# Expert 0's first products moved into the slot weights, high parts moved to GpSimd, two turn banks, and fillers in a softmax

## The chip, the cores and the metric

One Trainium2 chip, all 8 of its cores. Each core runs the same program on 4 of the 32 sequences. The metric is the device time of the slowest core in microseconds, a median of several runs. Nothing is exchanged between cores.

## The reference, cut to what matters

A small vision transformer with four layers. Each has its own attention and its own mixture of experts. The change touches the softmax of layer 2's attention and the soft mixture of layer 3:

```python
# layer 2's attention (in its ffn reference): 16 heads of width 16
q, k, v = (h @ Wq), (h @ Wk), (h @ Wv)
attn = softmax(q @ k.T / sqrt(16)); ctx = attn @ v; x = x + ctx @ Wo
# layer 3's soft mixture: E = 8 experts, S = 128 slots each, HID = 1024
logits = einsum('bnd,esd->bnes', xn, sn)
dispatch = softmax(logits, axis=1)                 # over the tokens
combine = softmax(logits.reshape(b, n, e * s), -1) # over all slots
slots = einsum('bnd,bnes->besd', xn, dispatch)
h = gelu(einsum('besd,edh->besh', slots, w1) + b1)
eo = einsum('besh,ehd->besd', h, w2) + b2
out = einsum('bmd,bnm->bnd', eo, combine)
```

## The kernel before, in words

A core holds T = 37 tokens of NSEQ = 4 sequences, 148 columns in all (COLS); a tile is two sequences, 74 rows. Activations stand turned in `m.xT` (two blocks of 128 features). PSUM `ps` has 8 banks of 512 words; `m.wide(bank, n)` views it as blocks of 256 words with 148 in use, two to a bank. Every engine has one stream of instructions in the order written, with semaphores between them; nothing is planned at run time.

**Softmax with 8 items.** `MaskedSoftmax` runs a software pipeline over items of four heads and one tile. `tensor_program` issues, for step i: the scores of i (bank i % 2), the turn of item i-2, the mix with the values of item i-3. VectorE finds the maximum and shifts, ScalarE exponentiates item i and copies the turned item i-2. Layer 1's attention (8 heads) has 4 items, layer 2's (16 heads) has 8. `keep_warm(n, bank)` issues n products of a zero tile that nobody reads; one is two records in the trace.

**Slot weights** (`slot_weights`). After the norm, 32 records at L2127 make the slot logits in banks 0 to 3; ScalarE copies them to `raw`, they are turned into banks 4 to 7 (L2135). Two softmaxes follow: `disp` over tokens, `comb` over slots. For the later products in rounded format each expert's dispatch weights are split into `parts`: a high part, written twice (ScalarE L2181, or GpSimd L2251 for experts 3, 5 and 7), and a low part, the difference (GpSimd L2255). TensorE turns the parts expert by expert (`turn_dispatch`, L2145) into bank e % 4; ScalarE (even experts) and VectorE (odd ones) copy them to `to_slots` (`keep`, L2119). Behind experts 1 and 5 come the turns of `comb` (L2153), copied at L2192, then the turned column sums (L2165). ScalarE's order is two high parts, two exponentials of 1024 columns (L2185), then high parts and copies. Six warm products precede the first turn.

**Expert stage** (`soft_experts`). The first product is linear, so it is taken on the tokens and not on the slots: `raise_pair(e, pair)` (L2316) multiplies `m.xT` by two of the eight 128-column blocks of w1 (8 records, two blocks of one bank, banks 4 and 5 in turn); ScalarE adds b1 and writes the high part twice (L2415), VectorE the low part (L2450), both into `upT`. `turn` (L2328) turns the parts, ScalarE or VectorE copies them (L2401), `raise_slots` (L2340) multiplies by `to_slots` and so sums over the tokens, ScalarE applies gelu (L2424, its table loaded at L2430), `draw` (L2350) applies the combine weights, `lower` (L2360) w2. Expert e+1's pairs are raised inside the 8 steps of expert e. Expert 0's four pairs have nothing to be put into and stand at the stage's head, ahead of the bias product (L2373) and of turns 0 and 1. L2340's first record opens the steady part. SyncE loads expert weights into a ring of four; expert 0's item is the eleventh.

Of the kernel before, what the change touches and what calls it, by code (L numbers as in the profile page):

```python
# [9 lines left out]
F32R = mybir.dt.float32r  # L10
# [877 lines left out]
class MaskedSoftmax:  # L888
# [1191 lines left out]
def slot_weights(nc, m, slotsT, combT, csumT, to_slots, mean_scale, out_scale, backT):  # L2080
# [5 lines left out]
    with m.scope() as ctx:  # L2086
# [30 lines left out]
        def keep(eng, copy, e):  # L2117
            eng.wait_ge(D_["turned"], e + 1)
            copy(to_slots[:STACK, e, :, :].rearrange("p s n -> p (s n)"), m.ps[:STACK, e % 4, :]).then_inc(kept[e % 2], 1)  # L2119

        with m.block() as block:
            @block.tensor
            def _(pe):
# [45 lines left out]
            def _(act):  # L2169
# [41 lines left out]
            def _(dve):  # L2211
# [46 lines left out]
def soft_experts(nc, m, to_slots, combT, csumT, mean_scale, out_scale, backT):  # L2258
# [11 lines left out]
    with m.scope() as ctx:  # L2270
        upT = m.sbuf(ctx, "l3f_upT", [128, 2, KF, NSEQ, PARTS, T], F32R)
# [5 lines left out]
        S = {n: m.sem("l3f_" + n) for n in ("upT_made", "high", "low", "turned", "raised", "gelued", "drawn", "back_kept",  # L2277
# [5 lines left out]
        def w1(e):  # L2283
# [392 lines left out]
```

## Time and profile before

| | us |
|---|---|
| median of 3 runs (467.95 to 468.93) | 468.43 |
| the profiled execution | 471.02 |
| its span, slowest core (core 1) | 469.2 |
| spans of the 8 cores | 463.8 to 469.2 |
| TensorE busy (share of the span) | 431.8 (92%) |
| VectorE, ScalarE, GpSimd busy | 209.9, 194.1, 49.6 |

The slowest core's span lies inside the profiled execution's own time. Busy times are sums over stages with different limits. A row of the timeline gives a start, a length, the engine and the line; "x16" counts records run together, and the bracket is the idle time of the engine before it with what released it. "PEclk" in a stretch is the mean granted share of TensorE's full clock of 2.4 GHz; the other level is 1.2 GHz, 0.50. Most durations below are read on core 0, whose clock was full in the stages concerned.

### The profile page before, as it was taken

To read this page: it belongs to the slowest core of one execution; us is meant where nothing else is said; L and a number is where in the kernel's file an instruction comes from. 1 tells how busy PE (TensorE), PEld (TensorE's weight loads), DVE (VectorE), ACT (ScalarE), POOL (GpSimd) and SP (SyncE) were. 2 spreads that over 40 slices of the span, in tenths; PEclk is the share of its full clock that TensorE was granted. 3 is DMA by queue.
4 is the path that set the end of the run, shared out by engine and by line. 5 is a ranking of instruction groups with operands and counts; after the bars stand their busy time and mean duration, and the time that the engine had idled before them with its cause. 6 is when DMAs were issued, how large, how long until landed. Compare 5 with 4: busy or idle time off the path is not lost. (4 is left out here: it accounts for less than half of the span.)

```text
span 469.2 us, 8531 instructions; the slowest of 8 cores (463.8 to 469.2 us)
## 1 busy us (share of the span) xinstructions
PE 431.8 (92%) x3332; PEld 393.3 (84%) x3332; DVE 209.9 (45%) x533; ACT 194.1 (41%) x441; POOL 49.6 (11%) x55
## 2 busy tenths in 40 slices
PE   7888989989889899999888878899999999999995
PEld 6746868876667899999877867799999999999995
DVE  1583544556454384232249656543332423323321
ACT  3203142056442442353162216776365545546430
POOL 1180000100220040000005312100000000000000
PEclk9998999998998899999999999999999999999999
DMA  8991296190000029888840000000050432500000
GB/s 224 295 341 62 84 331 218 41 328 19 0 1 1 3 70 245 234 249 250 250 140 1 0 1 0 1 2 2 0 180 18 163 93 89 179 1 2 1 0 14
DMA packets 7231, 48.53 MB, mean 103 GB/s; under 512 B 852, under 2 KB 1384, under 8 KB 1800
## 3 DMA queue, kind: packets, MB, share of 16 engines
q1 hardware_dynamic: 6996, 47.75, 33.1%
q8 instruction: 27, 0.44, 0.4%
q10 hardware_dynamic: 196, 0.24, 0.2%
q14 instruction: 12, 0.10, 0.1%
HBM read 47.83 MB, written 0.15 MB: 102 GB/s over the span
## 5 line engine op out<-in xcount | busy, mean ns | idle before, releaser
L2424 ACT ACTIVATE l3f_hid<-ps,l3f_mean_scale 128x512 f32<-128x512 f32 x64 | 44.4, 694 | 54.1 <-PE ps L2340 54.1
L2350 PE MATMUL ps<-l3f_combT,l3f_hid 128*128 128x37 f32 x512 | 61.4, 278 | 0.0
L2350 PEld LDWEIGHTS ps<-l3f_combT,l3f_hid 128*128 128x128 f32 x512 | 59.8, 192 | 0.0
L132 PE MATMUL ps<-warm 128*128 128x128 f32 x326 | 45.6, 292 | 5.8 <-PEq L93 3.3
L2450 DVE SCALAR_TENSOR_TENSOR l3f_upT<-ps,pack_l3f,l3f_upT 128x148 fp32r<-128x148 f32 x64 | 20.8, 368 | 63.5 <-ACT l3f_upT L2415 63.5
L132 PEld LDWEIGHTS ps<-warm 128*128 128x128 f32 x326 | 42.5, 205 | 8.1 <-issue 5.7
L2316 PE MATMUL ps<-xT,ring 128*128 128x148 f32 x256 | 38.9, 296 | 0.8 <-DVE l3f_upT L2450 0.8
L2360 PE MATMUL ps<-l3f_backT,ring 128*128 128x148 f32 x256 | 38.5, 295 | 0.7 <-DVE l3f_backT L2459 0.7
L2328 PEld LDWEIGHTS ps<-l3f_ident,l3f_upT 128*111 128x111 f32 x256 | 34.9, 177 | 4.3 <-DVE l3f_upT L2450 0.6
L1625 PE MATMUL ps<-xT,ring 128*128 128x148 f32 x256 | 35.7, 300 | 0.9 <-ACT l2m_share L1698 0.9
L2415 ACT ACTIVATE l3f_upT<-ps,pack_l3f 128x296 fp32r<-128x296 f32 x64 | 29.3, 514 | 16.0 <-PE ps L2316 16.0
L1666 PE MATMUL ps<-l2m_hid,ring 128*128 128x148 f32 x256 | 35.8, 303 | 0.0
L1625 PEld LDWEIGHTS ps<-xT,ring 128*128 128x128 f32 x256 | 34.6, 200 | 1.1 <-ACT l2m_share L1698 1.1
L1666 PEld LDWEIGHTS ps<-l2m_hid,ring 128*128 128x128 f32 x256 | 35.0, 202 | 0.2 <-issue 0.2
L2316 PEld LDWEIGHTS ps<-xT,ring 128*128 128x128 f32 x256 | 33.7, 190 | 1.0 <-DVE l3f_upT L2450 1.0
L2360 PEld LDWEIGHTS ps<-l3f_backT,ring 128*128 128x128 f32 x256 | 33.9, 190 | 0.8 <-issue 0.7
L2328 PE MATMUL ps<-l3f_ident,l3f_upT 128*111 128x128 f32 x256 | 33.2, 252 | 0.5 <-DVE l3f_upT L2450 0.5
L1727 DVE TENSOR_TENSOR l2m_hid<-l2m_act_out,l2m_share 128x148 f32<-128x148 f32 x56 | 19.8, 362 | 30.9 <-ACT l2m_act_out L1704 30.7
L2340 PE MATMUL ps<-l3f_up,l3f_to_slots 111*128 111x512 f32 x64 | 31.2, 488 | 0.0
L2401 DVE CAST l3f_up<-ps 111x512 fp32r<-111x512 f32 x32 | 22.0, 687 | 18.1 <-PE ps L2328 18.1
L1704 ACT ACTIVATE l2m_act_out<-ps,pack_l2f 128x148 f32<-128x148 f32 x56 | 20.8, 385 | 16.9 <-PE ps L1625 8.0
L2459 DVE COPY l3f_backT<-ps 128x296 f32<-128x296 f32 x32 | 14.9, 467 | 23.3 <-PE ps L2350 23.0
(466 smaller groups left out, 635.6 us busy)
## 6 DMA issues: line engine op xcount, KB each, us to landing
ring<-in_experts_dram SPq DMA_DIRECT2D x36, 1024.0 KB, 9.2
pack_l2a<-in_pack_l2a_dram SPq DMA_DIRECT2D x1, 1684.0 KB, 23.5
pack_l<-in_pack_l_dram SPq DMA_DIRECT2D x1, 1662.0 KB, 15.8
pack_l3a<-in_pack_l3a_dram SPq DMA_DIRECT2D x1, 1299.0 KB, 9.3
pack_l2f<-in_pack_l2f_dram SPq DMA_DIRECT2D x1, 1072.0 KB, 20.6
pack_l3f<-in_pack_l3f_dram SPq DMA_DIRECT2D x1, 1058.0 KB, 12.4
pack_l0a<-in_pack_l0a_dram SPq DMA_DIRECT2D x1, 1025.0 KB, 10.6
ring<-in_tok_w_dram SPq DMA_DIRECT2D x2, 384.0 KB, 6.8
```

What stands on the lines that cost most here:

```text
L132: self.nc.tensor.matmul(self.ps[:, bank, :128], self.warm[:, :], self.warm[:, :], start=True, stop=True)
L1625: mm = self.nc.tensor.matmul(self.raised_in(c), self.w1(e)[:, k, f * 128:(f + 1) * 128], self.m.xT[:, k, :], start=(k == 0), stop=(k == KD ...
L1666: mm = nc.tensor.matmul(back.sums[:, d, :], self.w2(e)[:, f, d * 128:(d + 1) * 128], hid[:, e % 2, f, :], start=False, stop=(e == E - 1 an ...
L1704: nc.scalar.activation(act_out[:, c % 4, :], self.raised_in(c), ACT.Gelu_apprx_tanh, bias=b1[:, e, f:f + 1]).then_inc(S["gelued"], 1)
L2316: mm = nc.tensor.matmul(raised_token(e, f), w1(e)[:, k, f * 128:(f + 1) * 128], m.xT[:, k, :], start=(k == 0), stop=(k == KD - 1))
L2328: mm = nc.tensor.matmul(m.ps[:STACK, 2 + half, q * 128:(q + 1) * 128], upT[:, e % 2, half * KH + q, s, :, :].rearrange("p c t -> p (c t)") ...
L2340: nc.tensor.matmul(m.ps[:, half, :], to_slots[:STACK, e, s, :], up[:, n % 2, half * HALF:(half + 1) * HALF], start=True, stop=True).then_i ...
L2350: mm = nc.tensor.matmul(m.ps[:, 6, f * T:(f + 1) * T], hid[:, n % 2, f * 128:(f + 1) * 128], combT[:, e, s * T:(s + 1) * T], start=True, s ...
L2360: mm = nc.tensor.matmul(back.sums[:, d, :], w2(e)[:, f, d * 128:(d + 1) * 128], backT[:, e % 2, f, :], start=False, stop=(e == E - 1 and f ...
L2401: copy(up[:, n % 2, half * HALF:(half + 1) * HALF], m.ps[:STACK, 2 + half, :]).then_inc(up_kept[half], 1)
L2415: nc.scalar.activation(upT[:, e % 2, f, :, 0:PARTS:2, :], src, ACT.Identity, bias=b1[:, e, f:f + 1]).then_inc(S["high"], 1)
L2424: nc.scalar.activation(hid[:, n % 2, half * HALF:(half + 1) * HALF], m.ps[:, half, :], ACT.Gelu, scale=mean_scale[:, e, s:s + 1]).then_inc ...
```

## The change

- `RaisedTokens` now holds `raise_pair` and the two splits. Expert 0's pairs are issued inside the slot weights: pairs 0 and 1 in the place of the six warm products (banks 2 and 3), pairs 2 and 3 after turn 3 and the first combine copies (banks 4 and 5). Their high and low parts are woven into ScalarE's and VectorE's orders there. The head of the expert stage loses them; the gelu table is loaded after the rounded identity.
- The dispatch turns use banks 0 and 1 only, so turn e waits for the copy of turn e-2.
- GpSimd makes the high parts of experts 2 to 7, ScalarE those of 0 and 1 alone.
- In every masked softmax a warm product is issued after the scores of each item from the fifth on (bank 5).

The diff, cut:

```diff
             scores(i)
+            if i >= 4:
+                self.m.keep_warm(1, 5)
...
+class RaisedTokens:
+    FIRST = 10
+    KH = KF // 2
+    def __init__(self, nc, m, ctx):
+        self.nc, self.m = nc, m
+        self.upT = m.sbuf(ctx, "l3f_upT", [128, 2, KF, NSEQ, PARTS, T], F32R)
+        self.made, self.high, self.low = (m.sem("l3f_" + n) for n in ("upT_made", "high", "low"))
+    def w1(self, e):
+        return self.m.ring[(self.FIRST + e) % RING][:, :ITEM // 2].rearrange("p (k f) -> p k f", k=KD)
+    def token(self, e, f):
+        pair = f // 2
+        return self.m.wide(2 + pair if e == 0 else 4 + pair % 2, 2)[:, f % 2, :]
+    def tensor(self, pe, e, pair):
+        if pair == 0:
+            self.m.wait_item(pe, self.FIRST + e, 0)
+        if e > 0:
+            pe.wait_ge(self.low, 2 * (e * self.KH + pair - 1))
+        for f in (2 * pair, 2 * pair + 1):
+            for k in range(KD):
+                mm = self.nc.tensor.matmul(self.token(e, f), self.w1(e)[:, k, f * 128:(f + 1) * 128], self.m.xT[:, k, :],
+                                           start=(k == 0), stop=(k == KD - 1))
+        mm.then_inc(self.made, 1)
+    def scalar(self, act, e, pair):
+        act.wait_ge(self.made, e * self.KH + pair + 1)
+        for f in (2 * pair, 2 * pair + 1):
+            src = self.token(e, f).rearrange("p (s o t) -> p s o t", o=1, t=T).broadcast_to([128, NSEQ, 2, T])
+            self.nc.scalar.activation(self.upT[:, e % 2, f, :, 0:PARTS:2, :], src, ACT.Identity,
+                                      bias=self.m.w["l3f_b1"][:, e, f:f + 1]).then_inc(self.high, 1)
+    def vector(self, dve, e, pair):
+        dve.wait_ge(self.high, e * KF + 2 * pair + 2)
+        for f in (2 * pair, 2 * pair + 1):
+            self.nc.vector.scalar_tensor_tensor(self.upT[:, e % 2, f, :, 1, :],
+                                                self.token(e, f).rearrange("p (s t) -> p s t", t=T),
+                                                self.m.w["l3f_b1"][:, e, f:f + 1], self.upT[:, e % 2, f, :, 0, :], ALU.add,
+                                                ALU.subtract).then_inc(self.low, 1)
...
-            copy(to_slots[:STACK, e, :, :].rearrange("p s n -> p (s n)"), m.ps[:STACK, e % 4, :]).then_inc(kept[e % 2], 1)
+            copy(to_slots[:STACK, e, :, :].rearrange("p s n -> p (s n)"), m.ps[:STACK, e % 2, :]).then_inc(kept[e % 2], 1)
...
                 def turn_dispatch(e):
                     pe.wait_ge(D_["low"], e + 1)
-                    if e >= 4:
-                        pe.wait_ge(kept[e % 2], (e - 4) // 2 + 1)
+                    if e >= 2:
+                        pe.wait_ge(kept[e % 2], e // 2)
                     for s in range(NSEQ):
-                        mm = nc.tensor.transpose(m.ps[:STACK, e % 4, s * SL:(s + 1) * SL],
+                        mm = nc.tensor.transpose(m.ps[:STACK, e % 2, s * SL:(s + 1) * SL],
...
-                m.keep_warm(6, 0)
+                raised.tensor(pe, 0, 0)
+                raised.tensor(pe, 0, 1)
                 for e in range(E):
                     turn_dispatch(e)
                     if e % HALF == 1:
                         turn_combine(e // HALF)
+                    if e == 3:
+                        pe.wait_ge(C_["kept"], 2)
+                        raised.tensor(pe, 0, 2)
+                        raised.tensor(pe, 0, 3)
...
                 exp_combine(1)
-                for e in range(2, E):
-                    if e % 2 == 0:
-                        split_high(e)
-                        keep(act, nc.scalar.copy, e - 2)
-                    if e % HALF == 3:
-                        keep_combine(e // HALF)
-                keep(act, nc.scalar.copy, E - 2)
+                raised.scalar(act, 0, 0)
+                keep(act, nc.scalar.copy, 0)
+                keep_combine(0)
+                keep(act, nc.scalar.copy, 2)
+                raised.scalar(act, 0, 1)
+                keep(act, nc.scalar.copy, 4)
+                raised.scalar(act, 0, 2)
+                keep_combine(1)
+                keep(act, nc.scalar.copy, 6)
+                raised.scalar(act, 0, 3)
...
                 sum_dispatch(0)
+                raised.vector(dve, 0, 0)
+                keep(dve, nc.vector.tensor_copy, 3)
                 sum_combine(0)
-                keep(dve, nc.vector.tensor_copy, 3)
                 sum_dispatch(1)
                 keep(dve, nc.vector.tensor_copy, 5)
+                raised.vector(dve, 0, 1)
                 sum_combine(1)
                 dve.wait_ge(D_["summed"], 2)
                 nc.vector.reciprocal(mean_scale[:, :, :], mean_scale[:, :, :]).then_inc(D_["inverted"], 1)
                 nc.vector.reciprocal(out_scale[:, :], out_scale[:, :]).then_inc(C_["inverted"], 1)
                 keep(dve, nc.vector.tensor_copy, 7)
+                raised.vector(dve, 0, 2)
+                raised.vector(dve, 0, 3)
...
-                    if e > 1 and e % 2 == 1:
+                    if e > 1:
                         pool.wait_ge(D_["expd"], e // HALF + 1)
                         nc.gpsimd.tensor_copy(parts[:, e, :, 0:2, :], twice(e)).then_inc(D_["pool_high"], 1)
-                        pool.wait_ge(D_["pool_high"], e // 2)
+                        pool.wait_ge(D_["pool_high"], e - 1)
                     else:
-                        pool.wait_ge(D_["high"], 1 + e // 2 + (e > 0))
+                        pool.wait_ge(D_["high"], e + 1)
...
-                pe.wait_ge(combT_kept, TILES)
-                for pair in range(KH):
-                    raise_pair(0, pair)
...
-                for pair in range(KH):
-                    split_high(0, pair)
-                    if pair == 1:
-                        nc.scalar.preload_act_table_set(GELU_TABLES)
+                nc.scalar.preload_act_table_set(GELU_TABLES)
...
-                for pair in range(KH):
-                    split_low(0, pair)
```

## Rows read from the trace of the kernel before

**Rows 1.** Span and mean granted clock of core 1, the slowest core.
```profile
core 1: 469.2 us, clock 0.975
```

**Rows 2.** Core 1: length; busy us of PE, PEld, DVE, ACT, POOL; PEclk, DMA, GB/s.
```profile
330.00:440.00 110.00, 110.00 (x913) 107.47 (x911) 37.45 (x85) 57.67 (x108) 0.00 (x0) 1.00 0.23 77
```

**Rows 3.** Timeline of core 0, slot weights: start, length, engine, line, operation [idle before <- releaser].
```profile
287.10 1.50 PE L132 MATMUL ps<-warm 128*128 128x128 f32 x12
...
288.73 0.90 POOL L2255 TENSOR_TENSOR l3d_parts<-l3d_disp,l3d_parts 128x148 fp32r<-128x148 f32 x2 [9.33 <-ACT l3d_parts L2181]
...
289.99 1.10 ACT L2185 ACTIVATE l3c_comb<-ps,l3c_mx 74x1024 f32<-74x1024 f32 x1
...
291.42 0.57 ACT L2119 CAST l3f_to_slots<-ps 111x512 fp32r<-111x512 f32 x1
...
292.01 0.44 POOL L2251 CAST l3d_parts<-l3d_disp 128x296 fp32r<-128x296 f32 x1
...
292.12 0.69 PE L2145 MATMUL ps<-ident,l3d_parts 128*111 128x128 f32 x4 [1.22 <-POOL l3d_parts L2255]
```

**Rows 4.** Timeline of core 0, head of the last expert stage, same columns.
```profile
297.19 2.23 PE L2316 MATMUL ps<-xT,ring 128*128 128x148 f32 x16
...
298.51 1.85 ACT L2415 ACTIVATE l3f_upT<-ps,pack_l3f 128x296 fp32r<-128x296 f32 x4 [0.64 <-PE ps L2316]
...
300.38 1.28 ACT L2430 ACT_TABLE_LOAD   x1
...
301.68 1.78 ACT L2415 ACTIVATE l3f_upT<-ps,pack_l3f 128x296 fp32r<-128x296 f32 x4
...
302.45 0.77 PE L2373 MATMUL ps<-l3f_csumT,pack_rows 8*128 8x148 f32 x4
...
303.50 0.65 DVE L2450 SCALAR_TENSOR_TENSOR l3f_upT<-ps,pack_l3f,l3f_upT 128x148 fp32r<-128x148 f32 x2 [0.23 <-ACT l3f_upT L2415]
...
304.20 0.61 PE L2328 MATMUL ps<-l3f_ident,l3f_upT 128*111 128x128 f32 x4 [0.45 <-DVE l3f_upT L2450]
...
304.64 0.45 PE L2340 MATMUL ps<-l3f_up,l3f_to_slots 111*128 111x512 f32 x1
```

**Rows 5.** Core 0: two groups by form (busy us, mean ns); two stretches as in rows 2.
```profile
L2119 DVE CAST l3f_to_slots<-ps 111x512 fp32r<-111x512 f32 x4 | 2.7, 685 | 1.5 <-PE ps L2145 1.4
...
L2192 ACT ACTIVATE l3f_combT<-ps 128x296 f32<-128x296 f32 x4 | 1.4, 415 | 0.6 <-PE ps L2153 0.6
...
295.80:297.22 1.42, 0.94 (x11) 0.73 (x9) 1.42 (x5) 0.97 (x3) 0.00 (x0) 1.00 0.00 0
297.35:297.90 0.55, 0.55 (x7) 0.55 (x6) 0.53 (x1) 0.48 (x2) 0.00 (x0) 1.00 0.00 0
```

**Rows 6.** L2127 and L2340 on cores 0, 1, 1, 5, 5; core 1's 292 to 294 us.
```profile
281.22 4.29 PE L2127 MATMUL ps<-xT,l3f_slotsT 128*128 128x148 f32 x32 [0.54 <-ACT xT L401]
...
281.18 4.29 PE L2127 MATMUL ps<-xT,l3f_slotsT 128*128 128x148 f32 x32 [0.54 <-ACT xT L401]
...
305.32 0.45 PE L2340 MATMUL ps<-l3f_up,l3f_to_slots 111*128 111x512 f32 x1
...
L2127 PE MATMUL ps<-xT,l3f_slotsT x32: 289/289/393, 275.8 to 279.8; 128*128 128x148 f32 x32
...
L2340 PE MATMUL ps<-l3f_up,l3f_to_slots x64: 442/492/499, 301.6 to 450.4; 111*128 111x512 f32 x64
...
292.00:294.00 2.00, 1.92 (x9) 1.78 (x10) 0.88 (x1) 1.67 (x5) 1.82 (x6) 0.55 0.00 0
```

**Rows 7.** Timeline of core 1, softmax with 8 items, and its output product.
```profile
138.12 0.40 ACT L951 ACTIVATE l2f_sm_turnedP<-ps 74x296 f32<-74x296 f32 x1
...
145.81 1.96 PE L994 MATMUL ps<-pack_l2f,l2f_sm_mixT 128*74 128x256 f32 x4
```

**Rows 8.** Busy time and clock behind the softmax, core 0, then core 1.
```profile
144.00:150.00 6.00, 6.00 (x38) 5.23 (x37) 1.09 (x3) 0.73 (x3) 0.00 (x0) 0.53 0.01 3
...
144.00:150.00 6.00, 5.98 (x40) 4.90 (x41) 1.23 (x4) 0.71 (x2) 0.00 (x0) 0.72 0.01 3
```

More of the change, by code:

```diff
@@ L2077, with slot_weights @@
 STACK = PARTS * T
-def slot_weights(nc, m, slotsT, combT, csumT, to_slots, mean_scale, out_scale, backT):
+class RaisedTokens:
[33 more added lines that the diff above has]
+                                                ALU.subtract).then_inc(self.low, 1)
+def slot_weights(nc, m, slotsT, combT, csumT, to_slots, mean_scale, out_scale, backT, raised):
     HALF = E // 2
@@ L2248, in _, with soft_experts @@
                 for e in range(E):
[L2249 removed]
+                    if e > 1:
                         pool.wait_ge(D_["expd"], e // HALF + 1)
                         nc.gpsimd.tensor_copy(parts[:, e, :, 0:2, :], twice(e)).then_inc(D_["pool_high"], 1)
[L2252 removed]
+                        pool.wait_ge(D_["pool_high"], e - 1)
                     else:
[L2254 removed]
+                        pool.wait_ge(D_["high"], e + 1)
                     nc.gpsimd.tensor_tensor(parts[:, e, :, 2, :], disp[:, e, :, :], parts[:, e, :, 0, :],
                                             ALU.subtract).then_inc(D_["low"], 1)
[L2258 removed]
+def soft_experts(nc, m, to_slots, combT, csumT, mean_scale, out_scale, backT, raised):
     FIRST = 10
@@ L2270, in soft_experts @@
     with m.scope() as ctx:
-        upT = m.sbuf(ctx, "l3f_upT", [128, 2, KF, NSEQ, PARTS, T], F32R)
+        upT = raised.upT
         up = m.sbuf(ctx, "l3f_up", [STACK, 2, F], F32R)
@@ L2276, in soft_experts @@
         back = TurnBack(nc, m, ctx, "l3f", 7, 6)
-        S = {n: m.sem("l3f_" + n) for n in ("upT_made", "high", "low", "turned", "raised", "gelued", "drawn", "back_kept",
+        S = {n: m.sem("l3f_" + n) for n in ("turned", "raised", "gelued", "drawn", "back_kept",
                                             "lowered")}
@@ L2306, in _ @@
             def _(pe):
-                def raise_pair(e, pair):
-                    j = e * KH + pair
-                    if pair == 0:
-                        m.wait_item(pe, FIRST + e, 0)
-                    if j >= 2:
-                        pe.wait_ge(S["low"], 2 * (j - 1))
-                    for f in (2 * pair, 2 * pair + 1):
-                        for k in range(KD):
-                            mm = nc.tensor.matmul(raised_token(e, f), w1(e)[:, k, f * 128:(f + 1) * 128], m.xT[:, k, :],
-                                                  start=(k == 0), stop=(k == KD - 1))
-                    mm.then_inc(S["upT_made"], 1)
                 def turn(i):
@@ L2323, in turn @@
                     e, s = divmod(n, NSEQ)
-                    pe.wait_ge(S["low"], e * KF + (half + 1) * KH)
+                    pe.wait_ge(raised.low, e * KF + (half + 1) * KH)
                     if i >= 2:
@@ L2387, in _ @@
                     if e + 1 < E and at in PAIRS_AT:
-                        raise_pair(e + 1, PAIRS_AT[at])
+                        raised.tensor(pe, e + 1, PAIRS_AT[at])
                     if e >= 1 and at in LOWERED_AT:
@@ L2408, in split_high @@
                 def split_high(e, pair):
-                    act.wait_ge(S["upT_made"], e * KH + pair + 1)
                     if e >= 2:
                         act.wait_ge(S["turned"], PER_EXPERT * (e - 1))
-                    for f in (2 * pair, 2 * pair + 1):
-                        src = raised_token(e, f).rearrange("p (s o t) -> p s o t", o=1, t=T).broadcast_to([128, NSEQ, 2, T])
-                        nc.scalar.activation(upT[:, e % 2, f, :, 0:PARTS:2, :], src, ACT.Identity,
-                                             bias=b1[:, e, f:f + 1]).then_inc(S["high"], 1)
+                    raised.scalar(act, e, pair)
                 def gelu(i):
@@ L2445, in _ @@
                 m.wait_loaded(dve, "l3f")
-                def split_low(e, pair):
-                    dve.wait_ge(S["high"], e * KF + 2 * pair + 2)
-                    for f in (2 * pair, 2 * pair + 1):
-                        nc.vector.scalar_tensor_tensor(upT[:, e % 2, f, :, 1, :],
-                                                       raised_token(e, f).rearrange("p (s t) -> p s t", t=T), b1[:, e, f:f + 1],
-                                                       upT[:, e % 2, f, :, 0, :], ALU.add, ALU.subtract).then_inc(S["low"], 1)
                 def keep_back(n):
@@ L2471, in _ @@
                     if e + 1 < E and at in PAIRS_AT:
-                        split_low(e + 1, PAIRS_AT[at])
+                        raised.vector(dve, e + 1, PAIRS_AT[at])
                 keep_back(STEPS - 1)
@@ L2484, in layer3_ffn @@
         backT = m.sbuf(ctx, "l3f_backT", [128, 2, KF, COLS])
-        slot_weights(nc, m, slotsT, combT, csumT, to_slots, mean_scale, out_scale, backT)
-        soft_experts(nc, m, to_slots, combT, csumT, mean_scale, out_scale, backT)
+        raised = RaisedTokens(nc, m, ctx)
+        slot_weights(nc, m, slotsT, combT, csumT, to_slots, mean_scale, out_scale, backT, raised)
+        soft_experts(nc, m, to_slots, combT, csumT, mean_scale, out_scale, backT, raised)
 def store(nc, m, out):
```

4 lines of the change are left out of this document (removed).

## The prediction

> **What bounds the kernel now.** I began with spans and clocks by core: core 1 ends last, 469.2 us [rows 1]. Then the busy time by stretch: TensorE is busy in all of the 110 us inside the last expert stage, at the full clock [rows 2]. So that stage costs its TensorE work, and what can be won is the time at which it starts. The change leaves its work as it is and moves 16 multiplications of expert 0 ahead of it. So I read the timeline of the slot weights and of the stage's head, on core 0, which held the full clock there [rows 3, 4]: the first product of the steady part (L2340) starts at 304.64. Last I read which cores lost clock, and where [rows 6, 8].
>
> In rows 4 the head is a ladder. Expert 0's 16 multiplications start at 297.19; ScalarE starts on them at 298.51, loads a table from 300.38, and ends its eighth high part at 303.46; VectorE ends the last low part at 304.15; only then does the second turn start, at 304.20. In the slot weights TensorE has a hole meanwhile: 1.22 us before the third turn, at 292.12 [rows 3].
>
> **Slot weights and head, laid out anew.** I put the new order of each engine on core 0's time line, with durations from rows 3 to 5.
>
> *GpSimd.* It casts (0.44) and subtracts (0.45 to 0.47) for each of experts 2 to 7; with 0.05 for the hand-over I count 0.96 an expert. From 289.63, where the first two end, it is done at 295.4; before, 295.8. The casts stand in no one's way, because the third turn will wait for a bank until after 292.6, and expert 2's low part is there at 290.6. ScalarE is rid of three casts.
>
> *TensorE.* Pairs 0 and 1 (16 records, 2.23 us with the tail of the last, some 2.1 to issue [rows 4]) take the place of 12 filler records (1.50), from 287.10 to 289.22. The first turn can't go before GpSimd's first low part, 288.73 + 0.45 = 289.2 [rows 3], so they are free. Turns 0 and 1 and the first combine turn end as before, at 290.9. With two banks the third turn waits for slot copy 0, which is behind ScalarE's second long exponential (end 291.17) and now behind its first two high parts (0.95, and 0.58 for the copy): 292.6. Before, it started at 292.12. So the two banks and the new place cost 0.5 here. Turns 2 and 3 end their issue at 293.6; then stand pairs 2 and 3, until 295.7, and only then turn 4. That is the dear place: ScalarE has nothing from 294.95 (its fourth high part) to 296.5.
>
> *ScalarE from 296.5*: copy 4 (0.58), two high parts (0.95), two combine copies (0.72), copy 6 (0.58), two high parts (0.95), column sums and identity (0.48 [rows 5]), table load (1.28): 5.54 in all, less about 0.1 of overlap at the seams: ready for the first up-turn copy at 301.95.
>
> *VectorE*: copy 5 at 297.0 (0.69), low parts of pair 1 (0.65), combine sum and two reciprocals (1.42 [rows 5]), copy 7 (0.69), low parts of pairs 2 and 3 (1.30), with the same overlap: 301.7.
>
> *TensorE again*: the second combine turn and turns 6 and 7 end at 298.4; bias product (0.69) after the column sums, at 300.55; slot copy 7 is there at 300.5; up-turn 0 at 301.25; up-turn 1 waits for the last low part, 301.75. First product after ScalarE's copy of up-turn 0 (302.0 to 302.6): **302.63, against 304.64: 2.0 us less**. What follows is the same TensorE work at 100%, so all of it stays; what is late next are ScalarE's chain and VectorE's, 0.2 us apart. Bounds: if ScalarE's order were no hindrance, VectorE's own busy time after its exponentials would still end near 300, 3.5 us less; if each of the some ten hand-overs in the new chain costs 0.1 more than I laid, 1.0 less. No new wait meets SyncE: its loads wait for the same events, and expert 0's weights have nothing to wait for at 287. The bank waits of expert 1 count the same low parts as before.
>
> The table load is the place to ask the Trainium skill. In the rows it takes 1.28, starts 0.02 after the activations before it and is followed by the next at 301.68 [rows 4]. The page "ScalarE: Activation LUTs" (What ACT_TABLE_LOAD costs) gives about 1283 ns and a drain of about 1380 ns beside it. By the page ScalarE would be ready at 303.3, and the gain 0.7 instead of 2.0. The trace shows the load and no drain.
>
> **The clock.** Core 1 ran turns and copies at 0.55 of the clock in 292 to 294 and reached L2340 at 305.32, with the same start at 281.2: 0.7 more than core 0. Core 5 lost more: 275.8 to 301.6 is 25.8 us where core 0 needs 23.4, so 2.4 for a longer drop [rows 6]. These drops follow TensorE's thin stretch between 289 and 292. The new order has dense work before it (to 289.2) but a longer gap in it (290.9 to 292.6 instead of 292.1), 2.1 us of multiplications behind it which a drop doubles, and a second thin stretch, 298.4 to 301.7, right ahead of the steady part, where each us at half clock costs 0.5. A drop of the seen size (0.7 to 2.4) fits either place. I take one of 1.4, the middle, for the slowest core after; it had 0.7 before. Kept ends: 0 and 3.2.
>
> **Softmax fillers.** Only the attention with 8 items reaches i = 4, so four times 0.25 us (12 records are 1.50) are added. Those are on the path: after filler 4 everything is 0.25 late, of which keeping item 2 (138.12, [rows 7]) covers 0.05; stepping on by items, the two interleaved chains come out 0.44 us later at the end. Ends: 0.2 (gaps cover most) and 1.0 (all on the path). Against this stands the drop behind it: core 0 held 0.53 of the clock and core 1 0.72 in 144 to 150, busy throughout [rows 8]; the output product there took 1.96 for four records [rows 7]. Whether four fillers between 136 and 142 lift work at 144 is unknown: the last filler is over before 142, and what follows (17-column products) is thin as before. So I take no gain on a core like core 1 and half of the difference, 0.6 (0.19 of 6 us is 1.1), on one like core 0. Ends: 0 and the whole, 2.8 (0.47 of 6).
>
> **Sum for the slowest core.** Core 1: 2.0 for the order, 0.7 for its old drop, less 1.4 for a new one, less 0.44 is 0.9 less. Core 0: 2.0 and 0.6 less 0.44, less 1.4, is 0.8 less, and it ended ahead of core 1. The maximum over cores falls by about 1.0 to 1.2, as a core without the new drop gains 2.3 and the slowest need not be one with it: 1.1. The profiled execution took 471.02 with a span of 469.2, so 1.8 lie around the span; the span would be 468.1, that execution 469.9. The median of the runs is 468.43, 2.6 below the profiled execution; the same step gives **467.3**.
>
> **Rivals.** *No drop.* The earlier dense work keeps the clock up in both thin stretches on the slowest core: 2.0 + 0.7 - 0.44 = 2.3 less, 466.1. For it: core 0 kept the clock with less work. Against it: two thin stretches now, and the slowest of eight cores counts.
> *The fillers work.* The clock stays up behind the softmax: the cores gain 1.0 to 2.4 more beside the 1.1: about 465.8. Against: their place.
> *Drop at the head, slower.* A drop takes pairs 2 and 3 or the first steps of the steady part, and its longer form (2.4), with the fillers (0.44) and a further 1.4 in the second stretch: 4.2 against 2.7 of gain, 1.0 to 1.5 slower, 469.6. It decides from the point where lost clock behind 292 passes 2.3 us on the slowest core.
> *Nothing to be seen.* The chain is 1.0 longer than laid (hand-overs, copies found in the other order): the gain shrinks to 0.1 to 0.6: 468.1.
> *The table load drains.* At the new place it follows four activations on other data. A second piece as long as the load's 1.28 leaves 0.7 of the 2.0: no gain after the fillers: 468.5. In its own sentence: it is the rule of the page named above.
>
> **How the numbers follow.** Differences under 0.2% (0.94 us) can't be told from none. Forecast 0.42 (its own range 466.7 to 468.0; two thirds of it faster by over 0.2%, a third within), no drop 0.18, fillers 0.09, drop at the head 0.13, nothing 0.15, drain 0.03. Faster 0.28 + 0.18 + 0.09 = 0.55; within 0.14 + 0.15 + 0.03 = 0.32; slower 0.13. Range 465.7 to 468.8: it leaves out the drop at the head and the ends of the fillers' case.
>
> **What would show it.** Between L2127's first record and L2340's first: 21.4 us on a core without a drop (now 23.4), and ScalarE idle some 1.5 us before the copy of turn 4. GpSimd's last subtraction near 14.1 after L2127's start. The third turn released by ScalarE's copy, not by GpSimd. In the softmax the time from the first to the last maximum grows by 0.3 to 0.5, and the clock in the 6 us behind it is still 0.5 to 0.8. It is wrong if that clock is 1.0, if the head gains under 1, or if the last expert stage's TensorE is not full from L2340 on.

## The result, and the profile after

Before: 469.31 us, median of 20 runs beside the changed kernel (lowest 467.95). After: 468.44, median of 20 (lowest 466.10). The ratio is 0.9966, 95% interval 0.9952 to 0.9980: 0.34% faster, about 1.6 us. (A second comparison, further below, gives 0.9995.) It was forecast as 1.1 us less, and the time lies inside the range. In some runs here and in the experiments below, the cores of a die ran long stretches at a lower clock; the medians hold those runs, the ratios leave them out (so the two medians, 0.87 apart, don't give the ratio), and every length is read on cores without that, but for one piece of before that is told below.

Spans of the cores in the two profiled executions are shorter on average, though not on all: 466.6 us before, 464.0 after. About 1.4 of that 2.6 is not the change (see the last piece below). After:

```profile
core 0: 462.8 us, clock 0.983
...
core 7: 465.3 us, clock 0.980
```

The page, on core 7, shows TensorE still at 92% and ScalarE a little relieved (194.1 before), GpSimd a little fuller (49.6):

```profile
span 465.3 us, 8523 instructions; the slowest of 8 cores (462.3 to 465.3 us)
...
PE 428.4 (92%) x3328; PEld 391.2 (84%) x3328; DVE 209.2 (45%) x533; ACT 192.9 (41%) x438; POOL 50.8 (11%) x58
```

The lines have moved: the slot logits are now L2178, the turns L2196, their copies L2170, the moved multiplications L2110, the high parts L2119, the low parts L2125, turns of the parts in the head L2371, the first product L2383. Here is the timeline of core 0 from the slot logits to the first product, after (columns as in rows 3):

```profile
276.70 4.29 PE L2178 MATMUL ps<-xT,l3f_slotsT 128*128 128x148 f32 x32 [0.54 <-ACT xT L401]
...
282.57 2.18 PE L2110 MATMUL ps<-xT,ring 128*128 128x148 f32 x16
...
287.33 0.58 ACT L2170 CAST l3f_to_slots<-ps 111x512 fp32r<-111x512 f32 x1
...
288.06 1.10 PE L2196 MATMUL ps<-ident,l3d_parts 128*111 128x128 f32 x8 [1.68 <-ACT l3f_to_slots L2170]
...
288.99 2.18 PE L2110 MATMUL ps<-xT,ring 128*128 128x148 f32 x16
...
290.21 0.48 POOL L2318 TENSOR_TENSOR l3d_parts<-l3d_disp,l3d_parts 128x148 fp32r<-128x148 f32 x1
...
291.64 0.59 ACT L2170 CAST l3f_to_slots<-ps 111x512 fp32r<-111x512 f32 x1 [1.49 <-PE ps L2196]
292.12 0.92 ACT L2119 ACTIVATE l3f_upT<-ps,pack_l3f 128x296 fp32r<-128x296 f32 x2
...
292.92 0.73 ACT L2248 ACTIVATE l3f_combT<-ps 128x296 f32<-128x296 f32 x2
...
293.51 0.61 ACT L2170 CAST l3f_to_slots<-ps 111x512 fp32r<-111x512 f32 x1
...
293.98 0.96 ACT L2119 ACTIVATE l3f_upT<-ps,pack_l3f 128x296 fp32r<-128x296 f32 x2
...
294.51 0.29 PE L2221 MATMUL ps<-ident,l3c_csum 74*8 74x74 f32 x2 [0.93 <-DVE l3c_csum L2285]
...
294.83 0.28 ACT L2267 ACTIVATE l3f_csumT<-ps 8x148 f32<-8x148 f32 x1
...
295.24 1.20 DVE L2125 SCALAR_TENSOR_TENSOR l3f_upT<-ps,pack_l3f,l3f_upT 128x148 fp32r<-128x148 f32 x4
...
295.26 0.74 PE L2413 MATMUL ps<-l3f_csumT,pack_rows 8*128 8x148 f32 x4 [0.46 <-ACT l3f_csumT L2267]
...
295.33 1.28 ACT L2462 ACT_TABLE_LOAD   x1
...
297.27 0.76 PE L2383 MATMUL ps<-l3f_up,l3f_to_slots 111*128 111x512 f32 x1 [0.17 <-ACT l3f_up L2441]
```

From 276.70 to 297.27 are 20.57 us, where before took 304.64 - 281.22 = 23.42 [rows 3, 4, 6]. The gain in order is 2.85. The last row also shows the other half of the result: the first product takes 0.76 where before it took 0.45 [rows 4]. TensorE's clock falls to the lower of its two levels just there; such a stretch at 1.2 GHz is called a drop below. The windows of core 0 around it, then of core 7 (columns as in rows 2):

```profile
297.00:301.00 4.00, 3.83 (x18) 3.56 (x17) 0.69 (x1) 1.65 (x4) 0.00 (x0) 0.57 0.00 0
```

```profile
288.00:292.00 4.00, 3.17 (x17) 3.21 (x18) 2.61 (x6) 2.70 (x7) 3.13 (x8) 0.71 0.02 4
...
300.00:304.00 4.00, 4.00 (x21) 3.75 (x21) 0.34 (x1) 2.11 (x5) 0.00 (x0) 0.59 0.00 0
```

I cut every core's time in these two executions into the same pieces, by the starts of the first or last record of a line: the softmax (first to last maximum, L925), its tail (to the last addition, L1002), the head (slot logits to first product) and the rest (first product to the start of the last instruction, 0.05 ahead of the span's end). A number in brackets counts cores.

| us | before | after |
|---|---|---|
| softmax | 9.93 (8) | 10.15 (8) |
| its tail | 8.38 (6), 9.82 (2) | 8.38 (6), 6.94 (1), 9.51 (1) |
| head | 23.42 to 23.45 (4), 24.05 to 24.14 (3), 25.76 (1) | 20.57 (5), 22.25 (3) |
| rest | 163.79 to 163.88 (8) | 165.5 (8) |

The rest does the same work as before and takes about 1.67 more on all eight cores: that is the drop in the window at 297 to 301. Three cores (core 7 among them) have another, in the window at 288 to 292, on pairs 2 and 3: 1.68. Core 7's timeline shows what it does to the ladder; the second group of pairs takes 3.77 instead of 2.18, and copy 4 comes 3.16 after the one before instead of 1.49:

```profile
277.46 4.29 PE L2178 MATMUL ps<-xT,l3f_slotsT 128*128 128x148 f32 x32 [0.54 <-ACT xT L401]
...
289.83 3.77 PE L2110 MATMUL ps<-xT,ring 128*128 128x148 f32 x16
...
294.08 0.59 ACT L2170 CAST l3f_to_slots<-ps 111x512 fp32r<-111x512 f32 x1 [3.16 <-PE ps L2196]
...
299.71 0.65 PE L2383 MATMUL ps<-l3f_up,l3f_to_slots 111*128 111x512 f32 x1 [0.17 <-ACT l3f_up L2441]
```

So for one core softmax, head and rest come to +0.22, -2.85, +1.67, which is 0.96 less than a core of before without a drop in the head; on three cores +1.68 more, which is 0.72 more than such a core. Averaged over the eight cores of each execution, drops of before included, the three pieces come to 0.87 less.

Two pieces that the edits don't touch move the spans as much as the change does. One is the program ahead of the softmax (129.6 to 133.8 us before, 129.1 to 132.4 after). The other lies between softmax and slot logits: 126.8 us at the least, up to 4.5 more. Two things explain the latter. A core with a drop of the clock there (core 1 of the changed kernel at 154 us, shown below) takes 128.5. And before, cores 0 to 3 were granted 0.81 of the full clock in three stretches between 176 and 227 us, where cores 4 to 7 were not: they took 129.6, or 131.3 with a drop as well, so 2.8 more each. Cores 1 and 4 of before in one of these stretches (columns as in rows 2):

```profile
194.00:199.00 5.00, 5.00 (x35) 5.00 (x35) 0.00 (x0) 0.78 (x2) 0.00 (x0) 0.81 0.73 215
```

```profile
194.00:199.00 5.00, 5.00 (x42) 5.00 (x42) 0.53 (x2) 1.47 (x4) 0.00 (x0) 1.00 0.58 180
```

The changed kernel's profiled execution has no such stretch. Four cores of eight with 2.8 more make the 1.4 us in the mean of the spans; core 1 was the slowest of before because of it.

### The profile page after: what moved, and what is told of

Its sections match the earlier page's. It is cut to its first block and busy times, and to the rows that moved or that the text cites. A ratio compares the mean times of both kernels' runs of the same rounds, so it can differ in the third digit from the quotient of the medians.

```text
span 465.3 us, 8523 instructions; the slowest of 8 cores (462.3 to 465.3 us)
## 1 busy us (share of the span) xinstructions
PE 428.4 (92%) x3328; PEld 391.2 (84%) x3328; DVE 209.2 (45%) x533; ACT 192.9 (41%) x438; POOL 50.8 (11%) x58
## 5 line engine op out<-in xcount | busy, mean ns | idle before, releaser
L2125 DVE SCALAR_TENSOR_TENSOR l3f_upT<-ps,pack_l3f,l3f_upT 128x148 fp32r<-128x148 f32 x64 | 20.7, 367 | 63.3 <-ACT l3f_upT L2119 63.3
L2110 PE MATMUL ps<-xT,ring 128*128 128x148 f32 x256 | 41.4, 309 | 0.0
L2371 PEld LDWEIGHTS ps<-l3f_ident,l3f_upT 128*111 128x111 f32 x256 | 35.4, 179 | 3.9 <-issue 0.2
L2119 ACT ACTIVATE l3f_upT<-ps,pack_l3f 128x296 fp32r<-128x296 f32 x64 | 29.4, 517 | 17.7 <-PE ps L2110 17.7
L2110 PEld LDWEIGHTS ps<-xT,ring 128*128 128x128 f32 x256 | 36.4, 203 | 0.0
L2371 PE MATMUL ps<-l3f_ident,l3f_upT 128*111 128x128 f32 x256 | 33.6, 254 | 0.0
L1668 PE MATMUL ps<-l2m_hid,ring 128*128 128x148 f32 x256 | 33.5, 289 | 0.0
L1668 PEld LDWEIGHTS ps<-l2m_hid,ring 128*128 128x128 f32 x256 | 32.6, 190 | 0.2 <-issue 0.2
L2383 PE MATMUL ps<-l3f_up,l3f_to_slots 111*128 111x512 f32 x64 | 31.7, 495 | 0.2 <-ACT l3f_up L2441 0.2
```

The source lines that it names most:

```text
L1668: mm = nc.tensor.matmul(back.sums[:, d, :], self.w2(e)[:, f, d * 128:(d + 1) * 128], hid[:, e % 2, f, :], start=False, stop=(e == E - 1 an ...
L2110: mm = self.nc.tensor.matmul(self.token(e, f), self.w1(e)[:, k, f * 128:(f + 1) * 128], self.m.xT[:, k, :], start=(k == 0), stop=(k == KD ...
L2119: self.nc.scalar.activation(self.upT[:, e % 2, f, :, 0:PARTS:2, :], src, ACT.Identity, bias=self.m.w["l3f_b1"][:, e, f:f + 1]).then_inc(se ...
L2371: mm = nc.tensor.matmul(m.ps[:STACK, 2 + half, q * 128:(q + 1) * 128], upT[:, e % 2, half * KH + q, s, :, :].rearrange("p c t -> p (c t)") ...
L2383: nc.tensor.matmul(m.ps[:, half, :], to_slots[:STACK, e, s, :], up[:, n % 2, half * HALF:(half + 1) * HALF], start=True, stop=True).then_i ...
```

## Experiments

### Without the softmax fillers

```diff
-            if i >= 4:
-                self.m.keep_warm(1, 5)
```

> The changed kernel without the four softmax fillers. Theory A (the fillers cost their place on the path and keep no clock): from the first to the last maximum (L925) 9.9 us on every core, as before, instead of 10.15; behind it still 8.4 us with a drop of the clock on nearly every core; time 0.2 us under the changed kernel, no difference that can be told. Theory B (the fillers keep the clock up behind the softmax): the 8.4 stays on all cores and turns to 9.8 on some, and the time is 1 us or more above the changed kernel.

Softmax 9.92 to 9.93, as before the change. Tails 8.36 and 8.37 on cores 4 and 0, 9.80 on 1 and 5; head 20.57 on core 4, 22.24 or 22.25 on 0, 1 and 5; rest 165.5. No ratio is to be had of this run or of the next three. The four fillers cost 0.22, and head and rest are the same with and without them: what they keep of the clock doesn't reach that far. The longest tail is 9.80 here and 9.5 with them.

### The thin stretch ahead of the first product filled

```diff
+                pe.wait_ge(raised.low, 2)
+                m.keep_warm(4, 2)
                 pe.wait_ge(C_["csummed"], TILES)
...
                 mm.then_inc(C_["c_turned"], 1)
+                m.keep_warm(3, 2)
```

> The changed kernel with warm products in TensorE's second thin stretch: four ahead of the turned column sums, three behind them (bank 2, read out by then). Theory A (the drop at the first slot product is the answer to the thin stretch ahead of it, the same on all eight cores): no core drops there, the stretch from the first slot product to the end is 163.9 us on the cores instead of 165.5, and the time is 1.3 to 1.7 us lower than the changed kernel's; the stretch ahead of the product stays 20.6 (22.2 with an early drop) or grows by at most 0.3. Theory B (the drop comes from the dense work of all cores starting, whatever stands before it): 165.5 stays, no gain, 0 to 0.3 slower.

Core 0: timeline (the slot logits start at 273.69) and the window over the first product:

```profile
290.41 1.06 PE L132 MATMUL ps<-warm 128*128 128x128 f32 x8
...
291.63 0.88 PE L132 MATMUL ps<-warm 128*128 128x128 f32 x6
...
294.47 0.50 PE L2386 MATMUL ps<-l3f_up,l3f_to_slots 111*128 111x512 f32 x1 [0.34 <-ACT l3f_up L2444]
...
294.00:298.00 4.00, 3.66 (x29) 3.41 (x28) 1.33 (x4) 3.07 (x6) 0.00 (x0) 1.00 0.00 0
```

The clock stays at 1.00 over the first product, and the rest is 163.84 to 163.93 on all six cores that can be read. The seven warm products cost 0.21 (head 20.78 on cores 0, 5 and 7). They win about 1.67 on every core. The other drop is untouched: head 22.45 on cores 1, 4 and 6. The fillers do two things at once: they shorten TensorE's gaps, and they put products of another kind among the turns. Which of the two keeps the clock, these runs don't part.

### Both thin stretches filled

As above, and ahead of the third turn:

```diff
+                    if e == 1:
+                        pe.wait_ge(C_["expd"], 2)
+                        m.keep_warm(5, 7)
```

> As e2_fill_head, and five more warm products in the hole ahead of the third turn (behind the end of the second exponential, bank 7). Theory A: the early drops (three of eight cores of the changed kernel, 22.25 instead of 20.57 us from the first slot logit to the first slot product) are gone too, all cores at 20.6 to 20.9, rest 163.9; time 0 to 1 us below e2_fill_head. Theory B (early drops are bound to the earlier phase of the clock, not to the hole): one to four cores at 22.2 still.

Head 20.78 and rest 163.9 on all four cores that can be read. The window of core 4 where core 7 above had 0.71:

```profile
288.00:292.00 4.00, 3.67 (x32) 3.39 (x31) 2.72 (x6) 3.78 (x10) 3.68 (x9) 1.00 0.01 4
```

The five products lie in a gap in which TensorE waits anyway, and cost nothing. Four cores without a drop don't prove much alone; the later run without softmax fillers does.

### Pairs 2 and 3 later

```diff
-                    if e == 3:
+                    if e == 4:
                         pe.wait_ge(C_["kept"], 2)
                         raised.tensor(pe, 0, 2)
+                    if e == 5:
                         raised.tensor(pe, 0, 3)
```

> The changed kernel with pairs 2 and 3 behind turns 4 and 5 instead of both behind turn 3. Theory A (their place starves ScalarE): its idle time before the copy of turn 4 falls from 1.5 to about 0.4 us, and the head gets shorter by 0.3 to 1.0 us (20.57 to 19.6 to 20.3) on a core without an early drop. Theory B (VectorE's chain is the later one and does not hang on turn 4): the idle time moves and the head stays within 0.1 of 20.57.

Only cores 6 and 7 can be read, and both have the early drop: head 22.19 and 22.30, rest 165.5. That can't be told from 22.25. Inconclusive, so it was repeated with the stretches filled (below).

### Softmax fillers alone

The kernel before with the filler lines of the change, nothing else.

> The kernel before with the four softmax fillers alone. Theory A: first to last maximum 10.15 instead of 9.93 us, behind it 8.4 or 9.8 with drops as before, all else as before, time within 0.2% of before. Theory B (they are part of the gain): behind the maximum 7 us on most cores, time 1 us or more lower.

Ratio 0.9983 (0.9969 to 0.9997). The timeline's sources on core 0 (after the counts, the time from first to last):

```profile
L925 DVE TENSOR_REDUCE l2f_sm_mx<-ps x8: 450/461/464, 130.0 to 140.1; 74x4 f32<-74x296 f32 x8
...
L1002 DVE TENSOR_TENSOR xn<-ps,xn x2: 420/420/420, 146.7 to 149.6; 74x256 f32<-74x256 f32 x2
```

Softmax 10.15 on all cores, so 0.22 more once again. Tails: 8.38 on three cores, 9.39 to 9.50 on four, 6.94 on one. The long tails are some 0.3 shorter than the 9.82 of before. The head has a drop on seven cores of eight (23.9 to 24.1), the rest is 163.8. Core 6, with the short tail, is the one whose next piece has 128.5 instead of 126.8: its drop came later. The 0.3 on the long tails and the 0.22 of the fillers nearly cancel, so the pieces don't show where the ratio's 0.17% comes from; with its interval ending at 0.9997 I don't count on it.

### Two banks and GpSimd's high parts, no pair moved

The kernel before with `e % 2` for the turn's bank and the two waits of the change, and GpSimd making the high parts of experts 2 to 7:

```diff
-                        split_high(e)
                         keep(act, nc.scalar.copy, e - 2)
...
-                    if e > 1 and e % 2 == 1:
+                    if e > 1:
```

> The kernel before with the two banks for the turns and GpSimd making the high parts of experts 2 to 7; nothing of expert 0's pairs is moved and no filler added. Theory A (these two only make room for the moved pairs): from the first slot logit to the first slot product 23.0 to 23.5 us on a core without a drop (23.42 before), time within 0.2% of before. Theory B (relieving ScalarE is the gain): 22.4 or less, and 1 us or more lower.

Ratio 0.9970 (0.9954 to 0.9986). Timeline of core 0:

```profile
275.07 4.29 PE L2127 MATMUL ps<-xT,l3f_slotsT 128*128 128x148 f32 x32 [0.54 <-ACT xT L401]
...
285.64 1.10 PE L2145 MATMUL ps<-ident,l3d_parts 128*111 128x128 f32 x8 [0.89 <-ACT l3f_to_slots L2119]
...
297.75 0.45 PE L2339 MATMUL ps<-l3f_up,l3f_to_slots 111*128 111x512 f32 x1
```

The head is 22.69 on all eight cores (297.75 - 275.07 = 22.68 on this one): 0.73 less than 23.42, with no drop in it on any core, and the rest 163.8. This half of the change wins as much time as the whole (0.9966). It was expected at 23.0 to 23.5 (making room only) or at 22.4 or less (relief of ScalarE), and lies between. I had counted the relief of ScalarE as nothing.

### GpSimd's high parts alone, four banks

The same with the banks left at `e % 4`.

> The kernel before with GpSimd making the high parts of experts 2 to 7, with four banks for the turns. Theory A (relieving ScalarE of the high part between its second exponential and the copy of turn 0 is the 0.73 us of e6_banks_pool, the two banks cost a little): 22.4 to 22.7 us from the first slot logit to the first slot product on a core without a drop. Theory B (the two banks had a share in the gain): 23.2 to 23.4. In the time 0.1 to 0.3% under before either way.

Ratio 0.9992 (0.9963 to 1.002): too wide to tell. The pieces are plain: head 22.36 to 22.38 on all eight cores, no drop, rest 163.8. Timeline of core 0, where the third turn now waits 0.18 for GpSimd:

```profile
277.63 4.29 PE L2127 MATMUL ps<-xT,l3f_slotsT 128*128 128x148 f32 x32 [0.54 <-ACT xT L401]
...
287.96 0.69 PE L2145 MATMUL ps<-ident,l3d_parts 128*111 128x128 f32 x4 [0.18 <-POOL l3d_parts L2254]
...
299.99 0.44 PE L2339 MATMUL ps<-l3f_up,l3f_to_slots 111*128 111x512 f32 x1
```

That parts the 2.85. Freeing ScalarE of three casts: 23.42 - 22.36 = 1.06. Two banks: 22.69 - 22.36 = 0.33 back. The moved pairs: 22.69 - 20.57 = 2.12 (the softmax fillers, which this difference holds too, leave the head at 20.57 with and without them).

### Both stretches filled, no softmax fillers

The changed kernel with the two fillings above, and without `if i >= 4`.

> The changed kernel without the softmax fillers and with both fills of the slot weights (five warm products ahead of the third turn, seven around the turned column sums). Theory A (the two thin stretches cost the clock, the softmax fillers only cost): no drop between the first slot logit and 10 us behind the first slot product on any undisturbed core, 20.78 us to the first slot product, 163.9 from there, 9.93 in the softmax; 0.22 + 1.67 and for some cores 1.68 less than the changed kernel: 2 to 3 us under it, ratio to before 0.989 to 0.993. Theory B (what is won there comes back as another drop or wait): ratio 0.995 or more.

> e7_fills_no_sm again, on another chip or hour, for its ratio to before. Theory A (head 2.64 us shorter on every core, no drop at the head or in the slot weights): all eight cores at 20.78 and 163.9 again, ratio 0.991 to 0.995. Theory B (the first result was the luck of that chip): drops at the head on some cores, ratio over 0.996.

Ratio 0.9937 (0.9916 to 0.9959), and on a second chip 0.9926 (0.9901 to 0.9952). Core 0's timeline in the first, and its busy time and clock over the head:

```profile
278.55 4.29 PE L2176 MATMUL ps<-xT,l3f_slotsT 128*128 128x148 f32 x32 [0.54 <-ACT xT L401]
...
288.57 1.38 PE L132 MATMUL ps<-warm 128*128 128x128 f32 x10 [0.33 <-ACT l3c_comb L2245]
...
295.27 1.06 PE L132 MATMUL ps<-warm 128*128 128x128 f32 x8
...
299.33 0.50 PE L2387 MATMUL ps<-l3f_up,l3f_to_slots 111*128 111x512 f32 x1 [0.34 <-ACT l3f_up L2445]
...
275.00:310.00 35.00, 33.15 (x274) 31.29 (x273) 21.02 (x46) 24.03 (x51) 7.36 (x16) 1.00 0.00 1
```

Twice eight cores: head 20.78, rest 163.84 to 163.93, softmax 9.92. Both drops of the changed kernel are gone everywhere, for 0.21 us of filling. The tail of the softmax is as before: 8.38 on nine of the sixteen, 9.80 or 9.82 on five, 6.93 on two.

### The same with pairs 2 and 3 later

The kernel just above with the edit of "Pairs 2 and 3 later".

> e7_fills_no_sm with pairs 2 and 3 behind turns 4 and 5. With the clock full the question of e4_late_pairs can be read. Theory A (their place behind turn 3 starves ScalarE and costs the head): 20.1 us or less to the first slot product. Theory B (the idle time only moves, VectorE or TensorE are as late): 20.6 to 21.0.

Ratio 0.9943 (0.9915 to 0.9972). Timeline of core 0:

```profile
279.11 4.29 PE L2176 MATMUL ps<-xT,l3f_slotsT 128*128 128x148 f32 x32 [0.54 <-ACT xT L401]
...
293.60 0.91 ACT L2117 ACTIVATE l3f_upT<-ps,pack_l3f 128x296 fp32r<-128x296 f32 x2 [0.42 <-PE ps L2108]
...
296.04 0.59 ACT L2168 CAST l3f_to_slots<-ps 111x512 fp32r<-111x512 f32 x1 [0.92 <-PE ps L2194]
...
300.14 0.50 PE L2388 MATMUL ps<-l3f_up,l3f_to_slots 111*128 111x512 f32 x1 [0.34 <-ACT l3f_up L2446]
```

Head 21.03 to 21.05 on all eight, 0.25 more than 20.78. The expected 20.1 did not come. ScalarE's wait ahead of copy 4 is gone, but it now waits 0.42 for pair 2 and 0.92 ahead of copy 6, and the end is later.

### The changed kernel again

> The changed kernel itself, on the same chip as e7_fills_no_sm. Theory A: ratio to before 0.995 to 0.998, 20.57 or 22.25 us to the first slot product, 165.5 from there on every core. If another chip or day gives 163.9 there on some cores, the drop at the head is not tied to the work ahead of it.

On the chip of the run with both stretches filled (0.9937): 0.9995 (0.9972 to 1.0018), from four runs of 467.16 to 468.93. That is above the 0.995 to 0.998 expected, and no gain can be told from it; its interval and that of the first comparison (0.9952 to 0.9980) meet between 0.9972 and 0.9980. Here the early drop struck four cores (head 22.24), not three. The rest was 165.5 on seven; on core 3 the drop began about 1.5 us ahead of the first product and lasted longer (head 20.86, rest 166.48). The gain of the change is small; whether the number of cores with the early drop decides how small is not shown. Between this run and the one with both stretches filled lie 0.58%, 2.7 us, within the 2 to 3 expected.

### Fillers in the tail of the softmax

The kernel with both stretches filled, and a warm product behind each of four steps that follow the loop over items, in both masked softmaxes:

```diff
         self.tensor_turn(pe, last - 1)
+        self.m.keep_warm(1, 5)
         self.tensor_mix(pe, last - 2, values)
+        self.m.keep_warm(1, 5)
         pe.wait_ge(self.shifted, self.items)
         self.m.keep_warm(1, 0)
         self.tensor_turn(pe, last)
+        self.m.keep_warm(1, 5)
         self.tensor_mix(pe, last - 1, values)
+        self.m.keep_warm(1, 5)
```

> e7_fills_no_sm with four warm products in the tail of each masked softmax, between the last turns and mixes, where the thin stretch is. Theory A (fillers must stand in the thin stretch; the changed kernel's stood ahead of it): behind the last maximum of the softmax with 8 items the drop is gone on most cores, 6.9 to 7.9 us instead of 8.4 or 9.8, and the drop does not come back further on (126.8 us from there to the first slot logit). Time 0.5 to 1.5 us below e7. Theory B (a drop kept away here comes in the next thin stretch, as on the cores with 6.9 so far, which have 128.5 instead of 126.8 behind it): 6.9 to 7.9 and then 128.5: no gain or up to 1 us slower.

Ratio 0.9924 (0.9896 to 0.9951), lowest run 462.37 beside 468.09 before. Spans of two cores, then core 4's sources and its window over the tail:

```profile
core 0: 464.4 us, clock 0.984
...
core 4: 457.8 us, clock 0.999
```

```profile
L925 DVE TENSOR_REDUCE l2f_sm_mx<-ps x8: 451/462/463, 128.8 to 138.8; 74x4 f32<-74x296 f32 x8
...
L1002 DVE TENSOR_TENSOR xn<-ps,xn x2: 420/420/421, 144.6 to 146.3; 74x256 f32<-74x256 f32 x2
...
139.00:150.00 11.00, 10.10 (x92) 8.76 (x92) 4.38 (x15) 2.67 (x9) 0.73 (x1) 1.00 0.01 1
```

The tail is 7.50 on all eight cores, against 8.38 and 9.82 before. The window holds the full clock. The changed kernel on core 0 (tail 8.38), then on core 1 (tail 6.94), there and further on:

```profile
144.00:150.00 6.00, 6.00 (x36) 5.04 (x36) 2.84 (x11) 0.29 (x1) 0.12 (x1) 0.74 0.00 0
```

```profile
142.00:150.00 8.00, 7.54 (x73) 6.36 (x72) 3.01 (x9) 2.55 (x8) 0.00 (x0) 1.00 0.01 2
...
154.00:159.00 5.00, 5.00 (x29) 5.00 (x29) 2.01 (x15) 2.43 (x5) 0.00 (x0) 0.66 0.01 2
```

So 6.94 is the tail without a drop, 8.38 is one with one (1.44 more), 9.82 is 1.44 more again, and 7.50 is 6.94 with 0.56 of fillers. Core 1 passed the tail at full clock and lost it at 154: its next piece was 128.5 instead of 126.8. In the run with fillers in the tail 128.5 stands on core 0 alone. Three cores (2, 3 and 4) kept the clock to the last stretch; the slowest core still sets the time, so the ratio differs little from 0.9926, and the 0.5 to 1.5 us expected did not show in it. What parts the cores here lies mostly ahead of this softmax: its first maximum starts at 128.8 on core 4 and at 134.5 on core 5.

## Why the prediction was right, and which steps were not

**The bound and the mechanism: right.** The last expert stage costs its TensorE work; what was won is its earlier start, and the drop of the clock at its opening took over half of that back.

**The order: right in kind, mis-sized.** The laid sum was 2.0, measured 2.85, inside its bounds of 1.0 and 3.5. Step by step against the laid times from the first slot logit on: third turn at 11.38 laid, 11.36 measured, released by ScalarE's copy 0 and not by GpSimd, as said; GpSimd's last subtraction over at 14.1 laid, 13.99 measured (290.21 + 0.48 - 276.70); ScalarE idle 1.5 laid, 1.49 measured. From there the chain was laid too long: copy 4 starts at 14.94 (15.28 laid), the table load ends at 19.91 (20.73 laid), VectorE is through at 19.74 (20.5 laid). Of the 0.8, 0.34 lies ahead of copy 4 and belongs to TensorE: turns 2 and 3 were laid 0.1 too long, pairs 2 and 3 another 0.1 (2.1 against 2.0 to issue), and from them to copy 4 0.8 was laid and 0.64 measured. The other half lies behind copy 4, and there the failing term is the seams between ScalarE's instructions, for which I took 0.1 in all. In the timeline above copy 4 starts at 291.64 with a length of 0.59 and the two high parts behind it at 292.12: an overlap of 0.11. At the next four seams it is 0.12, 0.14, 0.14 and 0.11 (each start against the end before it), 0.6 in all. The Trainium skill states it on its page "ScalarE: Activation LUTs" (What ACT_TABLE_LOAD costs): activations behind one another overlap by about 93 ns. The trace has somewhat more, 0.11 to 0.14, and I had looked at that section for the load only.

**"The casts stand in no one's way": right for GpSimd, its other side left out.** ScalarE rid of three casts is worth 1.06 by itself (22.36 against 23.42), and ends the drops of this stage that four cores had before. I listed it and gave it no term.

**"Two banks and the new place cost 0.5 here":** the third turn's start agrees. Two banks alone cost 0.33 at the stage's end (22.69 against 22.36).

**"The dear place": wrong.** Pairs 2 and 3 ahead of turn 4 make ScalarE wait, 1.49, and still it is the better place by 0.25 (20.78 against 21.03 to 21.05, with the stretches filled). An idle time ahead of an instruction isn't the price of the order; what would be late instead has to be laid too.

**The clock at the head: places right, size and spread wrong.** I took one drop of 1.4 on the slowest core. Measured: 1.67 at the first product on all eight cores, so on the slowest too, and 1.68 more on three: 3.35 there, beyond the kept end of 3.2.

**The drop at the head, as a rival, came near.** It was to decide from 2.3 us lost behind 292 on the slowest core; on three cores 3.35 were lost. For the slowest core the pieces laid out as in the prediction give 2.85 + 0.7 - 3.35 - 0.22, a rise of 0.02; with the 2.0 as laid it would have been 0.87.

**The number: in part luck.** Over the eight cores the order won 0.85 more than laid and the fillers cost 0.22 less, while the clock in head and rest took 1.75 (2.30 lost after, 0.55 before) where the sum took 0.7. These misses cancel: the pieces come to 0.87 less, beside a forecast of 1.1 and ratios that say 1.6 in one comparison and 0.2 in the other. Nor was the core that the sum starts from a typical one: core 1 was the slowest of before through 2.8 us lost at a granted clock of 0.81 (without them core 4, 466.9, would have been), which the rows of the prediction don't show and which no term has.

**Fillers: cost half of that laid, and so was the gain.** 0.22 instead of 0.44 (10.15 against 9.93; 9.92 once they are out again). For a core like core 0, with the long drop, I laid a gain of 0.6. Six such tails were read with the fillers, 9.39 to 9.51, and all but one without them at 9.80 to 9.82 (the other 9.38): 0.3. Cores with the shorter drop gained nothing, as said (8.38). The stretch in which work is thin lies behind these fillers. Put into it, the same kind of filler removes the drop there on all cores (7.50).

**Table load: no drain.** The load at 295.33 lasts 1.28, the copy behind it starts at 296.63, 0.02 after its end. The drain of about 1380 ns that the Trainium skill gives on the same page, "ScalarE: Activation LUTs" (What ACT_TABLE_LOAD costs), isn't in this trace, after as before.

**Still open:** why a drop comes on some cores and not on others at the same place, and why cores 0 to 3 of before had the stretches at 0.81; what the 0.17% of the run with softmax fillers alone consists of; and whether the early drop's count is all that parts the two ratios of the changed kernel.

## What to carry to other kernels

Price an edit that moves work together with the thin stretch that it leaves: here 2.85 us of better order lost 1.67 to a drop of the clock that followed, and seven warm products at 0.21 us brought it back. Fillers go into the stretch where the work is thin, not ahead of it; and after each, look at the next thin stretch, where the drop may come instead. Before the large edit, test its small parts alone: the relief of ScalarE with two banks gave 0.9970, the whole change 0.9966 and 0.9995, both stretches filled 0.9937 and 0.9926.

## What the runs showed of the hardware

- In the changed kernel a drop begins at the same place on all eight cores (the first product; 297 us on core 0; in the repeat on seven, and a little ahead of it on the eighth), though the work there is dense: 3.83 of 4.00 us busy at a clock of 0.57. The kernels that keep expert 0's multiplications at the head (before and three experiments, 32 cores) have none there. What is thin is the work ahead of it: TensorE's gaps on core 0 between 293 and 297 are 0.93, 0.46 and 0.17 us. So here no gap as long as 1 us was needed for 1.2 GHz to follow.
- The drops cost nearly the same wherever they fall: 1.67 and 1.68 at the head, 1.7 in the piece behind the softmax (128.5 against 126.8) and 1.44 in its tail, where part of the time is waiting.
- A drop that is missing in one thin stretch can stand in the next. All eight cores with a tail of 6.93 or 6.94 (in eight profiles of six kernels) had 128.5 to 128.7 instead of 126.8 behind it. It is no strict exchange: three cores of the changed kernel with a tail of 8.38 had 128.5 as well, and with fillers in the tail (7.50) seven cores of eight had 126.8 or 126.9.
- Besides the two levels, cores 0 to 3 of before were granted 0.81 of the full clock in three stretches between 176 and 227 us, while the other four had 1.00 in the same time (in 5.00 us 35 products against 42, at one place). It cost 2.8 us a core in all (129.6 against 126.8).
- GpSimd's cast (0.43 to 0.44 for 128x296) and subtraction (0.47 to 0.48 for 128x148) keep their length beside a busy VectorE, and follow each other in 0.93 us an expert.
